# Last network: the last 64 columns of gate and up in one product of 128, and their high and low parts stacked in one down pass

### What is the reference?

```python
def _L1_ffn_ref(x, wq_gate, s_gate, wq_up, s_up, wq_down, s_down):
    DIM, HID, ZERO_POINT = 256, 704, 128.0

    def _qlinear(x, wq, scale):
        W = (wq.astype(jnp.float32) - ZERO_POINT) * scale[:, None]
        return jnp.einsum('bsd,hd->bsh', x, W)
    gate = _qlinear(x, wq_gate, s_gate)
    gate = jax.nn.silu(gate)
    up = _qlinear(x, wq_up, s_up)
    return _qlinear(gate * up, wq_down, s_down)
...
    x = x + _L1_xattn_ref(_layernorm(x, axis=-1), ctx_2048, ctx_2048)
    x = x + _L1_ffn_ref(_layernorm(x, axis=-1), L1_ffn_wq_gate, ...)
```

### What does the change do?

The gate's weights get 768 columns: the first 640 of the gate, the last 64 of up, and the last 64 of the gate. The up weights keep their first 640. The last unit of a half makes one product of 128 columns, whose rows 0 to 63 are up and rows 64 to 127 the gate. Its low parts are written to rows 64 to 127 of the high parts' tile, and the last 64 rows of the down weights are loaded twice, so that one pass over 128 rows does high by high and low by high; a second pass over 64 rows does high by low. The diff, without the change of layout on the host:

```diff
--- before.py
+++ after.py
@@ -37,6 +37,8 @@
 FF0 = 1024
 HID = 704
 HC = [min(128, HID - m) for m in range(0, HID, 128)]
+LAST = HC[-1]
+COLS = {"gate": HID + LAST, "up": HID - LAST}
 M = 64
 RANK_ROWS = 16
 GROUPS, GROUP = 3, 32
@@ -271,8 +273,8 @@
         def swiglu_weights(stack):
             sb = tensors(stack, "f1_")
             for n in ("gate", "up"):
-                kept.update({f"{n}_hi": sb(f"{n}_hi", [128, KT, HID], F32R),
-                             f"{n}_lo": sb(f"{n}_lo", [128, KT, HID], F32R), f"{n}_f": sb(f"{n}_f", [128, KT, HID]), f"s_{n}": sb(f"s_{n}", [128, len(HC)])})
+                kept.update({f"{n}_hi": sb(f"{n}_hi", [128, KT, COLS[n]], F32R),
+                             f"{n}_lo": sb(f"{n}_lo", [128, KT, COLS[n]], F32R), f"{n}_f": sb(f"{n}_f", [128, KT, COLS[n]]), f"s_{n}": sb(f"s_{n}", [128, len(HC)])})
             kept.update(d_scale=sb("down_scale", [128, D]), d_w=sb("down_w", [128, len(HC), D]))
         ffn1_in = sem("f1_w_in")
         ffn1_down_in = sem("f1_down_in")
@@ -1815,7 +1817,7 @@
             d_w = kept["d_w"]
             gate, hidden = ([probs[at][:, i * GH:(i + 1) * GH, :].rearrange("p h t -> p (h t)") for i in range(2)] for at in range(2))
             hidden_hi = sb("hidden_hi", [128, len(HC), HN], F32R)
-            hidden_lo = sb("hidden_lo", [128, len(HC), HN], F32R)
+            hidden_lo = sb("hidden_lo", [128, len(HC) - 1, HN], F32R)
             d_hi = sb("down_w_hi", [128, len(HC), D], F32R)
             d_lo = sb("down_w_lo", [128, len(HC), D], F32R)
             PROJ, YY = [banks[2:4], banks[0:2]], banks[4:8]
@@ -1853,9 +1855,11 @@
                     d_int = d_w[:, :, :].bitcast(I32)
                     for n in ("gate", "up"):
                         sp.dma_start(kept[f"s_{n}"][:, 0:full], a[f"s_{n}_full"]).then_inc(ffn1_down_in, 16)
-                        sp.dma_start(kept[f"s_{n}"][0:HC[-1], full:full + 1], a[f"s_{n}_last"]).then_inc(ffn1_down_in, 16)
+                        rows = slice(0, LAST) if n == "up" else slice(LAST, 2 * LAST)
+                        sp.dma_start(kept[f"s_{n}"][rows, full:full + 1], a[f"s_{n}_last"]).then_inc(ffn1_down_in, 16)
                     sp.dma_start(d_int[:, 0:full, :], a["ffn1_down"][0:128 * full, :].rearrange("(m p) n -> p m n", p=128)).then_inc(ffn1_down_in, 16)
-                    sp.dma_start(d_int[0:HC[-1], full, :], a["ffn1_down"][128 * full:HID, :]).then_inc(ffn1_down_in, 16)
+                    for rows in halves:
+                        sp.dma_start(d_int[rows, full, :], a["ffn1_down"][128 * full:HID, :]).then_inc(ffn1_down_in, 16)
                     sp.dma_start(kept["d_scale"][:, :], a["s_down"].unsqueeze(0).to_broadcast([128, D])).then_inc(ffn1_down_in, 16)
                     for j in range(B // 2):
                         sp.wait_ge(added, j + 1)
@@ -1886,7 +1890,7 @@
 
                         pool.wait_ge(ffn1_hi_done, i + 1)
                         for kt in range(KT):
-                            for cols in (slice(0, HID // 2), slice(HID // 2, HID)):
+                            for cols in (slice(0, COLS[n] // 2), slice(COLS[n] // 2, COLS[n])):
                                 pool.tensor_tensor(kept[f"{n}_lo"][:, kt, cols], kept[f"{n}_f"][:, kt, cols], kept[f"{n}_hi"][:, kt, cols].bitcast(F32),
                                                    ALU.subtract).then_inc(ffn1_lo_done, 1)
                     for i in range(2):
@@ -1916,16 +1920,14 @@
                         if o == 3:
                             low_weights(1, "up")
                         if o == 4:
-                            pool.wait_ge(ffn1_down_shift, 2)
+                            pool.wait_ge(ffn1_down_shift, 1)
                             for m in range(len(HC)):
-                                r = HC[m]
-                                pool.tensor_tensor(d_w[0:r, m, :], d_w[0:r, m, :], kept["d_scale"][0:r, :], ALU.mult).then_inc(ffn1_down_ready, 1)
+                                pool.tensor_tensor(d_w[:, m, :], d_w[:, m, :], kept["d_scale"][:, :], ALU.mult).then_inc(ffn1_down_ready, 1)
                         if o == 6:
                             norm.pool(pool, 5, 0)
                     for m in range(len(HC)):
-                        r = HC[m]
                         pool.wait_ge(ffn1_down_ready, m + 1)
-                        pool.tensor_copy(d_hi[0:r, m, :], d_w[0:r, m, :]).then_inc(down_high, 1)
+                        pool.tensor_copy(d_hi[:, m, :], d_w[:, m, :]).then_inc(down_high, 1)
                     for m in range(len(HC)):
                         r = HC[m]
                         pool.wait_ge(down_high, m + 1)
@@ -2015,9 +2017,8 @@
                         if u == 3:
                             high_weights(1, names[1])
                         if u == 4:
-                            act.wait_ge(ffn1_down_in, 7 * 16)
-                            for rows, ms in ((slice(0, 128), slice(0, full)), (slice(0, HC[-1]), slice(full, full + 1))):
-                                act.activation(d_w[rows, ms, :], d_w[rows, ms, :].bitcast(I32), ACT.Copy, bias=-ZERO_POINT).then_inc(ffn1_down_shift, 1)
+                            act.wait_ge(ffn1_down_in, 8 * 16)
+                            act.activation(d_w[:, :, :], d_w[:, :, :].bitcast(I32), ACT.Copy, bias=-ZERO_POINT).then_inc(ffn1_down_shift, 1)
 
                     def hidden_copy(u):
 
@@ -2033,8 +2034,9 @@
                         act.wait_ge(projected, 2 * u + 1)
                         if u >= 2:
                             act.wait_ge(gated, u - 1)
-                        act.activation(gate[u % 2][0:r, :], PROJ[u % 2][0][0:r, :], ACT.Silu,
-                                       scale=s_in["gate"][0:r, m:m + 1]).then_inc(silu_done, 1)
+                        rows = slice(0, r) if m < full else slice(LAST, 2 * LAST)
+                        act.activation(gate[u % 2][0:r, :], PROJ[u % 2][0][rows, :], ACT.Silu,
+                                       scale=s_in["gate"][rows, m:m + 1]).then_inc(silu_done, 1)
                         if u:
                             hidden_copy(u - 1)
                     hidden_copy(len(units) - 1)
@@ -2120,7 +2122,8 @@
 
                         r, m = HC[units[u][1]], units[u][1]
                         dve.wait_ge(hidden_high, u + 1)
-                        dve.tensor_tensor(hidden_lo[0:r, m, :], hidden[u % 2][0:r, :], hidden_hi[0:r, m, :].bitcast(F32), ALU.subtract).then_inc(hidden_low, 1)
+                        low = hidden_lo[:, m, :] if m < full else hidden_hi[LAST:2 * LAST, m, :]
+                        dve.tensor_tensor(low, hidden[u % 2][0:r, :], hidden_hi[0:r, m, :].bitcast(F32), ALU.subtract).then_inc(hidden_low, 1)
                     for u, (c, m) in enumerate(units):
                         r = HC[m]
                         if u == 4:
@@ -2130,7 +2133,7 @@
                         if u >= 2:
                             dve.wait_ge(hidden_high, u - 1)
                             dve.wait_ge(hidden_low, u - 1)
-                        dve.scalar_tensor_tensor(out=hidden[u % 2][0:r, :], in0=PROJ[u % 2][1][0:r, :], scalar=s_in["up"][0:r, m:m + 1],
+                        dve.scalar_tensor_tensor(out=hidden[u % 2][0:r, :], in0=PROJ[u % 2][1 if m < full else 0][0:r, :], scalar=s_in["up"][0:r, m:m + 1],
                                                  in1=gate[u % 2][0:r, :], op0=ALU.mult, op1=ALU.mult).then_inc(gated, 1)
                         if u == 0:
                             norm.vector_apply(dve, 5, 1)
@@ -2223,12 +2226,12 @@
 
                     def project_in(u, i):
                         c, m = units[u]
-                        r, cols, n = HC[m], slice(c * HN, (c + 1) * HN), names[i]
+                        cols, n = slice(c * HN, (c + 1) * HN), names[i]
                         if m == 0:
                             pe.wait_ge(norm.lo_ready, 2 * HB + 2 * c + 2)
-                        split_product(pe, PROJ[u % 2][i][0:r, :],
-                                      lambda kt: w_hi[n][:, kt, m * 128:m * 128 + r], lambda kt: w_lo[n][:, kt, m * 128:m * 128 + r],
-                                      lambda kt: norm.hi[:, kt, cols], lambda kt: norm.lo[:, kt, cols]).then_inc(projected, 1)
+                        split_product(pe, PROJ[u % 2][i][:, :],
+                                      lambda kt: w_hi[n][:, kt, m * 128:(m + 1) * 128], lambda kt: w_lo[n][:, kt, m * 128:(m + 1) * 128],
+                                      lambda kt: norm.hi[:, kt, cols], lambda kt: norm.lo[:, kt, cols]).then_inc(projected, 1 if m < full else 2)
                     norm.tensor(pe, 4, 0)
                     for u in range(STEPS):
                         scores(u)
@@ -2265,15 +2268,17 @@
                     def project_down(u):
 
                         c, k = units[u]
-                        r = HC[k]
                         pe.wait_ge(hidden_low, u + 1)
                         if u == 0:
                             pe.wait_ge(down_low, len(HC))
```

(15 more changed lines are left out.)

### Where does the old version spend its time?

The page is one execution under the profiler, slowest core; times in us unless marked ns, Lnnn a source line. Parts: engine busy times, 40 slices in busy tenths (PEclk is TensorE's granted clock), DMA queues, the critical chain, the costliest instruction groups (busy, mean ns, idle before and its releaser), DMA issues. The chain is left out here.

```text
span 898.6 us, 17031 instructions
## 1 busy us (share of the span) xinstructions
PE 822.8 (92%) x5691; PEld 696.4 (77%) x5694; DVE 701.8 (78%) x1140; ACT 579.7 (65%) x1400; POOL 504.2 (56%) x441
## 2 busy tenths in 40 slices
PE   5799999999999867789999999999999998788798
PEld 4688888888888746677888888888888887666587
DVE  6767867867877788688888888888988885799633
ACT  5566566566566465557776777677777774776432
POOL 4576576576585100347666667676777765485000
PEclk9899999999999989899999999999999998899999
DMA  9210110110100000101001010101010000300001
GB/s 299 89 48 1 47 47 0 47 47 0 47 13 1 1 1 1 58 1 39 22 0 58 0 58 0 58 0 58 0 58 0 13 1 1 104 1 2 1 1 47
DMA packets 9272, 28.56 MB, mean 32 GB/s; under 512 B 1520, under 2 KB 6192, under 8 KB 7056
## 3 DMA queue, kind: packets, MB, share of 16 engines
q1 hardware_dynamic: 9232, 28.04, 8.9%
HBM read 26.98 MB, written 1.05 MB: 31 GB/s over the span
## 5 line engine op out<-in xcount | busy, mean ns | idle before, releaser
L156 PE MATMUL bank_pair<-xT_hi,a_w_hi 128*128 128x512 f32 x256 | 111.5, 435 | 1.5 <-DVE xT_lo L147 1.5
L156 PE MATMUL bank_pair<-xT_lo,a_w_hi 128*128 128x512 f32 x256 | 102.7, 401 | 0.0
L156 PE MATMUL bank_pair<-xT_hi,a_w_lo 128*128 128x512 f32 x256 | 102.6, 401 | 0.0
L156 PE MATMUL bank_pair<-a_w_hi,xT_hi 128*128 128x256 f32 (+1 forms) x256 | 92.2, 360 | 5.6 <-POOL a_w_lo L1209 3.6
L1228 POOL TENSOR_TENSOR a_swapped<-a_swapped,rope 128x512 f32<-128x512 f32 x64 | 88.4, 1401 | 10.3 <-ACT a_swapped L1302 10.3
L456 POOL TENSOR_TENSOR a_swapped<-a_swapped,rope 128x512 f32<-128x512 f32 x32 | 49.9, 1560 | 67.3 <-ACT a_swapped L564 67.3
L156 PE MATMUL bank_pair<-a_w_hi,xT_lo 128*128 128x256 f32 (+1 forms) x256 | 86.2, 337 | 0.0
L156 PE MATMUL bank_pair<-a_w_lo,xT_hi 128*128 128x256 f32 (+1 forms) x256 | 86.1, 336 | 0.0
L117 POOL TENSOR_TENSOR ln_rstd<-ln_var_eps,ln_power 128x4 f32<-128x4 f32 x12 | 13.6, 1132 | 94.7 <-DVE ln_var_eps L111 94.6
L563 ACT ACTIVATE a_swapped<-bank_pair 32x512 f32<-32x512 f32 x32 | 18.9, 591 | 67.5 <-PE bank_pair L156 61.1
L533 ACT ACTIVATE og<-bank_pair,a_nmax 128x128 f32<-128x128 f32 x128 | 45.1, 378 | 24.2 <-DVE a_nmax L624 24.2
(11 more groups left out here) (283 smaller groups left out, 2657.9 us busy)
## 6 DMA issues: line engine op xcount, KB each, us to landing
slot_w_raw<-in_w SPq DMA_DIRECT2D x8, 1280.0 KB, 5.4
a_w_raw<-in_w SPq DMA_DIRECT2D x7, 1024.0 KB, 4.7
x_ffn_w<-in_ffn_w SPq DMA_DIRECT2D x2, 1024.0 KB, 9.4
x<-in_x SPq DMA_DIRECT2D x2, 512.0 KB, 5.5
a_w_raw<-in_w SPq DMA_DIRECT2D x2, 512.0 KB, 7.2
ctx<-in_ctx SPq DMA_DIRECT2D x1, 1024.0 KB, 16.5
out<-x SPq DMA_DIRECT2D x4, 256.0 KB, 2.6
f_gate_f<-in_ffn_gate SPq DMA_DIRECT2D x1, 704.0 KB, 4.3
```

The source lines that it names most:

```text
L156: last = pe.matmul(out, w, x, start=(kts[0] == 0 and i == 0), stop=(kts[-1] == KT - 1 and i == len(passes) - 1))
```

### What were the times without the change?

| | |
|---|---|
| time, median of 3 runs | 898.41 us (897.57 to 899.76) |
| profiled execution, its own time | 900.42 us |
| its span | 898.6 us |
| TensorE's granted clock, mean | 0.979 |
| PE busy | 822.8 us (92%), 5691 instructions |
| DVE busy | 701.8 us (78%) |
| ACT busy | 579.7 us (65%) |
| POOL busy | 504.2 us (56%) |
| 851.2 to 895.4 us: PE, DVE, ACT busy | 44.00, 17.45, 12.69 of 44.20 us |

### What was predicted before the run?

TensorE was taken to pace the last network: 3.7 us leave it, less 0.65 us of longer wait at the end, net 3.05 us. Predicted 895.4 us, range 894.0 to 897.7.

### Faster or slower?

The kernel needs nearly the same time, 0.23% less.

The changed kernel took 896.59 us (median of 17 executions, 893.97 to 898.90), the kernel before 899.07 us in the same rounds. The ratio is 0.9977 with a 95% interval of 0.9967 to 0.9986: by it the change is 2.1 us faster, with an interval of 1.3 to 3.0 us (the two medians lie 2.5 us apart).

A forecast was written before the change was run, and what follows sets the result against it.

The forecast's parts named there:

- TensorE sets the pace of the network, and one product fewer per half saves 1.38 us each: Last network, each half's last unit: one of two 64-column products goes, 6 passes or 1.38 us, twice for both halves.
- At the end the silu comes ahead of the multiplication, and the wait grows by about 0.65 us: End of the network: gate and up arrive together, so the 0.68 us silu delays the down product before the last, about 0.65 us.
- The stacked product drops 4 of 12 passes and so 0.47 us a half: Last unit's down product in each half: 4 of 12 passes go, at 0.118 us each, 0.47 us a half.
- The down weights' larger load and full-height products change no duration much: Preparation of the down weights: the larger load and full-height products were to change no duration much.
- a disturbance of the attention steps: Attention stage ahead: longer gate preparation and shifted ScalarE and GpSimd order cost a few tenths in several steps; about 901.5 us with a longer silu wait.
- Longer gate preparation on ScalarE is absorbed by its idle time: Gate weights, 768 columns for 704: some 0.12 us more for ScalarE each time, absorbed by 1.29 us idle before the gated output's copy.

### Why was the prediction right in its range and wrong in two of its steps?

The change made the kernel 2.1 us faster by the ratio of the times (0.9977; medians 899.07 and 896.59 us), where 3.05 us were forecast. In the traces the gain has two parts. The larger, 1.4 us of 1.94, arose ahead of the network and was not forecast: with the new preparation of the down weights, an addition and four normalizations of VectorE no longer stand long beside GpSimd's work. In the network itself only 0.55 us were gained: the merged product gives 1.97 us, and the stacked product takes 1.40 us back, because its passes alternate between 128 and 64 rows (the input rows that a pass sums over).

*TensorE sets the pace of the network, and one product fewer per half saves 1.38 us each: right.* The 6 passes of the merged product took 1.39 us in the chain of waits. With the merged product alone, the stacking undone, the stretch from the first down product to the last addition fell from 44.74 us (the same preparation, old products) to 42.77 us.

*At the end the silu comes ahead of the multiplication, and the wait grows by about 0.65 us: right in kind, 0.13 us short.* The down product of the unit before the last began 0.28 us behind the pass ahead of it before, and 1.06 us now: the wait grew by 0.78 us, of which the silu itself is 0.69. Two products fewer and this wait make 2.76 - 0.78 = 1.98 us, and 1.97 was measured with the merged product alone.

*The stacked product drops 4 of 12 passes and so 0.47 us a half: wrong in its sign.* The 8 passes of the first half took 2.31 us in place of 1.61. The estimate priced each pass at 0.118 us, which holds for passes of equal row count one behind the other. The trace of before already showed the price of a change: its 12 passes of 64 rows took 1.61 us, not 1.42, and the product behind them 2.96 for 2.77, 0.19 us more on the way in and again on the way out. The stacked form has 15 such changes in the two halves for 3 before, and 12 x 0.195 = 2.3 us turns a forecast gain of 0.94 us into a loss of 1.40. The runs show it by dose. With the second pass widened to 128 rows, which changes no row count at all, 8 passes took 0.94 us and the network stretch was 2.81 us shorter than in the changed kernel (15 changes fewer, 2.9 us by that price). With the same passes in an order that has half the changes, it was 1.59 us shorter (8 fewer, 1.56 us by that price). The Trainium skill, TensorEngine Tiling (Array Packing), section Key Properties, says that a change of the tiling mode, unlike a change of the tile, drains the engine. These traces agree where the rows change: 0.31 us from pass to pass across a change and 0.118 us without one. Where only the columns change they show no such cost: the old last product of 64 columns took 2.76 us for its 12 passes, and one of 128 columns 2.77.

*The down weights' larger load and full-height products change no duration much: wrong.* Their own durations hardly changed, but VectorE's operations beside them did. In the kernel before, an addition of VectorE with two operands in SBUF, 0.42 us alone, began 0.41 us before GpSimd's last scaling of the down weights ended, and took 3.07 us: through that scaling, two multiplications of GpSimd of about 1 us each and into the copy behind them. Four normalizations behind it took 4.10 us beside GpSimd's splitting of the same weights. A second profile of the unchanged kernel showed 3.05 and 4.08 us, so this is no chance of one execution. With the down weights' preparation alone put into the kernel before, they took 0.73 and 3.10 us, as in the changed kernel (0.72 and 3.10) and in the four variants of it (0.72 to 0.73 and 3.10 to 3.11). That it was GpSimd which held them up is read from the timelines; what the runs show is that the long durations go with the preparation. The prediction named a disturbance of the attention steps, but only as a way to lose time. The Trainium skill, SBUF — State Buffer, section SBUF: two separate sides, describes a pair of ports that VectorE and GpSimd share: whichever starts first has it for its whole instruction while the other is blocked, and an operation of VectorE with two operands in SBUF needs it against one of GpSimd that reads SBUF. The addition agrees with that in kind, 3.07 us for 0.42. It stood through the rest of one GpSimd instruction and two whole ones, though, not only to the end of the one under way.

*Longer gate preparation on ScalarE is absorbed by its idle time: right.* The gate's two preparing operations took 1.48 us for 1.38 and 1.36, and ScalarE still idled 1.31 us ahead of the gated output's copy, as it had 1.29.

The gain ahead of the network is smaller than the 3.35 us that the two VectorE operations save, since TensorE's clock fell there: 0.65 of full in the changed kernel from 836 to 840 us, while in the kernel before it stayed at 1.00 up to 852 us. TensorE had idled 2.76 us in both, until 835.42 us in the changed kernel and 837.92 us in the kernel before. In the one profile of the merged product alone the clock stayed at 1.00, and the attention stretch was 59.50 us for 61.07 to 61.10 in the four others with the full preparation, 1.6 us less. Over the timed executions the mean clock had a median of 0.979 with the preparation alone and 0.982 in the kernel before. It does not go by the kernel alone: over the executions of the merged product alone the mean clock ran from 0.975 to 0.982, over those of the kernel before from 0.975 to 0.985. What makes it fall in one execution and not in another stays open. So does the exact share of the gain ahead: the trace of the preparation alone is 1.37 us shorter there, but its times (ratio 0.9993, 0.9981 to 1.0004) are compatible with anything from a loss of 0.4 us to a gain of 1.7. As an estimate, the gain by the ratio of the times less the gain of the network stretch leaves 0.5 to 1.5 us ahead in the five kernels that have the whole preparation.

The forecast lay 1.2 us from the measured median, and inside its range partly by luck: a step of the network that cost 2.3 us too much was made up in part by a gain elsewhere that it did not foresee.

### What carries over to other kernels?

Count the changes of row count between neighbouring passes, not only the passes: here two passes of 128 and 64 rows cost as much as five of equal height (0.62 and 0.59 us). With the short pass filled to the full height, which here adds the product of the low parts, the kernel took 0.9951 of the time before, against 0.9977 for the change as it stood. And where VectorE and GpSimd both work from SBUF, look at what each instruction took in the trace against what it takes alone: here another preparation of some weights took 2.35 us off an addition of VectorE.

### What did the runs show of the hardware that was not expected?

- A change between passes over 128 and over 64 rows costs TensorE about 0.195 us, in either direction (0.31 us from pass to pass for 0.118), in the trace of the kernel before (two changes), of the changed kernel (8 in the last unit of the first half) and of the one with its passes in pairs (4). A change from 128 to 64 columns and back cost nothing that shows (12 passes in 2.76 us for 2.77).
- An addition on VectorE of 0.42 us stood for 3.07 us while GpSimd went through instructions one behind the other, and did so again in a second profile (3.05 us). A start at the same distance ahead of the end of GpSimd's scaling (809.57 against 809.97 us) led to 0.72 us in the changed kernel. What decides between the two stays open; the scaling covered 64 rows in the first case and 128 in the second.
